# Cross attention: keys copied by bank and split ahead of the queries, first scores issued ahead of the V projection

**Profiler page.** The page is one execution under the profiler, slowest core; times in us unless marked ns, Lnnn a source line. Parts: engine busy times, 40 slices in busy tenths (PEclk is TensorE's granted clock), DMA queues, the critical chain, the costliest instruction groups (busy, mean ns, idle before and its releaser), DMA issues.

```text
span 2742.7 us, 35299 instructions
## 1 busy us (share of the span) xinstructions
PE 2149.9 (78%) x11230; PEld 1426.8 (52%) x11230; DVE 1530.1 (56%) x2281; ACT 1263.8 (46%) x2296; POOL 693.5 (25%) x745
## 2 busy tenths in 40 slices
PE   4437777749999999999999999999999554436881
PEld 2225656526565565655656556565565333235881
DVE  3877676556565665656656466564655367740004
ACT  1236666526565565655656556565565300001220
POOL 1223343323122231222312223122231100003223
PEclk8769999869999999999999999999999876657996
DMA  1000000010010100101001010010100200006882
GB/s 52 0 1 0 0 0 0 0 50 25 25 50 25 47 27 25 50 25 47 28 25 50 25 48 26 25 50 25 49 26 25 80 0 0 0 13 241 299 292 85
DMA packets 75131, 127.51 MB, mean 46 GB/s; under 512 B 7521, under 2 KB 59361, under 8 KB 69217
## 3 DMA queue, kind: packets, MB, share of 16 engines
q1 hardware_dynamic: 66944, 71.65, 8.3%
q0 software_dynamic: 8160, 55.54, 5.7%
HBM read 116.95 MB, written 10.22 MB: 46 GB/s over the span
## 4 chain that ended last, share of the span: by engine, by line
PE 49%; issue 19%; DVE 16%; ACT 8%; DMA 3%; POOL 2%; SPq 1%; DVEq 1%; POOLq 0%; ACTq 0%
PE ps L1347 13%; PE ps L1320 11%; PE ps L1295 8%; PE ps L1398 4%; ACT prob_a L623 3%; PE ps L1510 3%; ACT q_dup L693 3%; DVE q_dup L944 3%; DMA ys<-sorted_y 2%; DVE k_st L954 2%; DVE nmax L921 2%; PE ps L1407 2%; DVE nmax_a L862 2%; PE ps L1258 2%; PE ps L1239 2%
## 5 line engine op out<-in xcount | busy, mean ns | idle before, releaser
L498 POOL TENSOR_SCALAR prob<-prob,rinv 128x1536 f32<-128x1536 f32 x256 | 396.2, 1548 | 1169.1 <-DVE rinv L926 1169.1
L1320 PE MATMUL ps<-k_st,q_dup 128*128 128x512 f32 x1536 | 465.8, 422 | 62.7 <-DVE k_st L954 51.6
L921 DVE TENSOR_REDUCE nmax<-ps 128x1 f32<-128x1536 f32 x256 | 448.0, 1750 | 74.4 <-PE ps L1320 58.3
L674 ACT ACTIVATE prob<-ps,nmax 128x1536 f32<-128x1536 f32 x256 | 394.8, 1542 | 204.7 <-DVE nmax L921 204.7
L1347 PEld LDWEIGHTS ps<-ident,prob 128*128 128x128 f32 x3072 | 362.3, 141 | 188.4 <-issue 100.5
L1347 PE MATMUL ps<-ident,prob 128*128 128x128 f32 x3072 | 445.4, 277 | 10.4 <-ACT probT L685 8.3
L685 ACT ACTIVATE probT<-ps 128x512 f32<-128x512 f32 x512 | 288.5, 595 | 316.3 <-PE ps L1347 316.3
L1398 PE MATMUL ps<-probT,v_b 128*64 128x512 f32 x1536 | 343.8, 597 | 0.3 <-DVE probT L936 0.3
L936 DVE COPY probT<-ps 128x512 f32<-128x512 f32 x256 | 177.0, 692 | 280.4 <-PE ps L1347 280.4
L1320 PEld LDWEIGHTS ps<-k_st,q_dup 128*128 128x128 f32 x1536 | 261.4, 190 | 136.3 <-DVE k_st L954 69.0
L944 DVE SCALAR_TENSOR_TENSOR q_dup<-ps,q_dup 64x512 fp32r<-64x512 f32 x128 | 88.1, 688 | 245.4 <-ACT q_dup L693 242.4
(11 more groups left out here) (195 smaller groups left out, 2906.6 us busy)
## 6 DMA issues: line engine op xcount, KB each, us to landing
memT<-in_ctxT SPq DMA_DIRECT2D x32, 1024.0 KB, 5.6
wq_s<-in_b_wq SPq DMA_DIRECT2D x32, 128.0 KB, 2.1
wk_s<-in_b_wk SPq DMA_DIRECT2D x32, 128.0 KB, 2.3
wm_s<-in_b_wm SPq DMA_DIRECT2D x32, 128.0 KB, 2.5
wv_s<-in_b_wv SPq DMA_DIRECT2D x32, 128.0 KB, 5.5
wo_s<-in_b_wo SPq DMA_DIRECT2D x32, 128.0 KB, 2.0
sorted_y<-zeros SPq DMA_DIRECT2D x1, 2944.0 KB, 11.1
ys<-sorted_y SPq DMA_DIRECT2D x23, 128.0 KB, 2.9
```

Of the source, the lines that this page charges most:

```text
L498: g.tensor_scalar(prob[:, u % NPROB, :], prob[:, u % NPROB, :], rinv[:, u:u + 1], 1.0, ALU.mult, ALU.mult)\
L674: a.activation(prob[:, u % NPROB, :], ps[:, 3 * (u % 2):3 * (u % 2) + 3, :], ACT.Exp, bias=nmax[:, u:u + 1], accum_out=rsum[:, u:u + 1]).t ...
L921: v.tensor_reduce(nmax[:, u:u + 1], ps[:, 3 * (u % 2):3 * (u % 2) + 3, :] .rearrange("p a n -> p (a n)"), AX, ALU.max, negate=True).then_i ...
L1320: last = pe.matmul(ps[:, 3 * (u % 2) + c, :], q_dup[:, h, part, qt * P:(qt + 1) * P], k_st2[:, h, c * 512:(c + 1) * 512], start=part == 0, ...
```

**Starting point.**

- time, median of 3 runs: 2748.79 us (2747.82 to 2753.45)
- profiled execution, its own time: 2744.55 us
- span of the profile: 2742.7 us
- PE busy: 2149.9 us (78%)
- DVE / ACT / POOL busy: 1530.1 / 1263.8 / 693.5 us
- mean granted clock of TensorE, whole span: 0.905
- stretch 600 to 2150 us (cross stage): PE busy: 1461.21 of 1550.00 us

**Reference program.**

```python
q = split_heads(xn @ Wq)                      # 16 heads of 64, 512 rows
k = concat([split(kv[..., :1024]), split(memories @ Wm)])   # 512 + 1024 keys
v = concat([split(kv[..., 1024:]), split(memories @ Wm)])   # the same memory rows
attn = softmax(q @ k.T * 64 ** -0.5)          # 512 x 1536 per head
out = (attn @ v) @ Wo + bo
```

**Patch.** In each turn ACT copies the K and memory projections out bank by bank, between its copies of transposed probabilities, and PE signals each of the three projections on its own. The high part of K for the first head is taken from PSUM and no longer from kv_f, and it goes ahead of the queries, as does the split of K on DVE. The last probT copy of ACT follows the queries. On PE the first scores of the next pair go ahead of its V projection.

```diff
@@ ACT
-                def qk_out(n):
-
+                def kf_out(n, c):
+                    a.wait_ge(b_pk, n * 3 + c + 1 + 1)
+                    a.activation(kv_f[:, c, :], ps[:, c, :], ACT.Copy).then_inc(b_kv, 1)
+
+                def k_high(n):
+                    a.activation(k_st2[0:64, 0, :], ps[0:64, 0:3, :], ACT.Copy).then_inc(b_khi_act, 1)
+
+                def q_out(n):
                     a.wait_ge(b_pq, n + 1 + 1)
                     for h in range(2):
                         for half in range(2):
                             a.activation(q_dup[64 * half:64 * half + 64, h, 0, :], ps[64 * h:64 * h + 64, 3, :],
                                          ACT.Copy, scale=DB ** -0.5).then_inc(b_hi, 1)
-                    a.wait_ge(b_pk, n + 1 + 1)
-                    a.activation(kv_f[:, 0:3, :], ps[:, 0:3, :], ACT.Copy).then_inc(b_kv, 1)
-                    a.wait_ge(b_kv, n + 1 + 1)
-                    a.activation(k_st2[0:64, 0, :], kv_f[0:64, 0:3, :], ACT.Copy).then_inc(b_khi_act, 1)
...
-                    for u in range(UNITS - 3, UNITS):
-                        pt_out(i, u)
+                    for c in range(2):
+                        if following:
+                            kf_out(i + 1, c)
+                        pt_out(i, UNITS - 3, (c + 1,))
                     if following:
-                        qk_out(i + 1)
+                        kf_out(i + 1, 2)
+                    pt_out(i, UNITS - 2)
+                    pt_out(i, UNITS - 1, (1,))
+                    if following:
+                        k_high(i + 1)
+                        q_out(i + 1)
+                    pt_out(i, UNITS - 1, (2,))
                     a.wait_ge(b_out, i + 1 + 1)
                     a.activation(oT[:, :], ps[:, 4, :], ACT.Copy).then_inc(b_o, 1)
...
-                qk_out(0)
+                for c in range(3):
+                    kf_out(0, c)
+                k_high(0)
+                q_out(0)
                 vf_out(0)
@@ DVE: qk_out_dve is cut in two, k_out_dve (K) and q_out_dve (queries), K first
+                def k_out_dve(n):
+
+                    v.wait_ge(b_kv, n * 3 + 3 + 1)
+                    v.tensor_copy(k_st2[64:128, 1, :], kv_f[64:128, 0:3, :].rearrange("p a n -> p (a n)"))\
+                        .then_inc(b_khi_dve, 1)
...
                     if following:
-                        qk_out_dve(i + 1)
+                        k_out_dve(i + 1)
+                        q_out_dve(i + 1)
                         rowmax(i + 1, 0)
@@ PE
-                        project(0, wk_s, own(i + 1))
+                        project(0, wk_s, own(i + 1)).then_inc(b_pk, 1)
                     turn(i, UNITS - 3, (0,))
                     if following:
-                        project(1, wm_s, lambda k: memT[:, k, 0:512])
+                        project(1, wm_s, lambda k: memT[:, k, 0:512]).then_inc(b_pk, 1)
...
                     last.then_inc(b_out, 1)
                     if following:
+                        first_scores(i + 1)
                         project_v(i + 1)
-                        first_scores(i + 1)
```

More of the change, by code:

```diff
@@ L937, in pt_out_dve, with q_out_dve @@
                                   ps[:, 6 + cc % 2, :].rearrange("p (a n) -> p a n", a=4)).then_inc(b_pt_dve, 1)
-                def qk_out_dve(n):
+                def k_out_dve(n):
+                    v.wait_ge(b_kv, n * 3 + 3 + 1)
+                    v.tensor_copy(k_st2[64:128, 1, :], kv_f[64:128, 0:3, :].rearrange("p a n -> p (a n)"))\
+                        .then_inc(b_khi_dve, 1)
+                    for h in (1, 0):
+                        v.wait_ge((b_khi_act, b_khi_dve)[h], n + 1 + 1)
+                        o = 64 * (1 - h)
+                        v.tensor_tensor(k_st2[o:o + 64, h, :], kv_f[64 * h:64 * h + 64, 0:3, :].rearrange("p a n -> p (a n)"),
+                                        cast(k_st2[64 * h:64 * h + 64, h, :]), ALU.subtract).then_inc(b_lo, 1)
+                def q_out_dve(n):
                     v.wait_ge(b_hi, n * 4 + 4 + 1)
@@ L947, in qk_out_dve @@
                                 .then_inc(b_lo, 1)
[L948 to L955, removed]
                 def dve_pair(i, b, following):
@@ L978, in dve_pair @@
                     v.wait_ge(b_x, i + 1 + 1)
-                qk_out_dve(0)
+                k_out_dve(0)
+                q_out_dve(0)
                 rowmax(0, 0)
@@ L1301, in project_k @@
                     pe.wait_ge(b_w, n * 64 + 64 + 1)
-                    project(0, wk_s, own(n))
-                    project(1, wm_s, lambda k: memT[:, k, 0:512])
+                    project(0, wk_s, own(n)).then_inc(b_pk, 1)
+                    project(1, wm_s, lambda k: memT[:, k, 0:512]).then_inc(b_pk, 1)
                     project(2, wm_s, lambda k: memT[:, k, 512:1024]).then_inc(b_pk, 1)
```

**Predicted.** The prediction took PE to bound the cross stage, busy 46.35 of 48.94 us a turn. 31 boundaries x 1.40 us = 43.4 us plus about 1 us at the prologue gave 2748.8 - 44.4 = 2704.4 us, range 2696 to 2719.

**After the run.** The edit saved 2.3% of the run time.

The changed kernel takes 2686.23 us (median of 4 runs, 2685.13 to 2691.25) against 2749.60 us of the kernel before beside it (4 runs, 2747.82 to 2753.45): ratio 0.9771, 95% interval 0.9754 to 0.9788.

The account below looks back on a forecast made before the run.

Parts of the forecast that it names:

- the gap on PE in each turn: Boundary between head pairs: PE idle 1.40 us before the first scores; removing it at 31 boundaries gives 43.4 us.
- the gain at the start of the stage: Prologue of the cross stage: bank copies overlap the projections, worth about 1 us.
- the wait of the first scores for the low part of K: After the V projection ends at 1388.78, first scores wait until 1390.18 for K low on DVE: 1.40 us of PE.
- K copied by bank and K split ahead of the queries: ACT copies K banks (0.60 us each) in idle times; DVE splits K right after its last probT copy, ending near 1429.1.
- the early start of the splits: Boundary: DVE starts at 1424.44, ACT at 1425.3; query low parts end near 1432.2, 3.6 us before the weighting's end.
- V behind the first scores: PE at the boundary: the V projection placed after the next first scores adds nothing.
- The way in which it could have ended slower: K copies delay probT copies between transposes: 0.4 us lost at 31 boundaries, 12 us, 2761 us; slower given 0.03.

**Why the prediction was wrong.**

The main cause of the gain is that the splits of the next pair's K and queries start 4.2 us earlier against PE's work. In the kernel before, ACT sat idle for 3.57 us a turn ahead of its last copy of transposed probabilities, whose transposes PE makes only after 16 matmuls of the weighting of V, and all the splits stood behind that copy. In the turn read they ended at 1390.13 us, while PE had begun the V projection, the last work that it had beside them, at 1386.80 us, and so it waited. With that one copy moved behind the splits in the kernel before, and nothing else changed, a turn fell from 48.87 to 47.19 us, which is all that the full change reaches (47.20 us).

The prediction had the wait and its removal right and two sizes in its sum wrong: the gap on PE in each turn, and the gain at the start of the stage.

- The prediction said that only a gap on PE is worth anything in this stage and that the largest is the wait of the first scores for the low part of K. This held: that wait is gone, PE's busy share of the stage rose from 94% to 97%, and a turn became shorter by just this gap.
- It put the gap at 1.40 us a turn, 43.4 us in all. This is the larger step that failed. 1.40 us is the idle time in the row, from the modelled end of the V projection's last matmul. Starts tell the length: V and first scores started 3.38 us apart, and the four matmuls of V take 1.72 us when something follows at once, so the gap was 1.66 us. From V to the output projection it was 4.87 us before and 3.20 us in the same order without the wait, which says the same. 31 x 1.66 = 51.5 us, and 31 turns became 51.5 us shorter. This is 8.1 of the 19.0 us by which the measured gain (63.4 us) exceeds the forecast one (44.4 us). The Trainium skill, "TensorE: Matmul & The Clock Gate", section "Step-by-step: what each phase is for", says that the drain of one matmul overlaps the filling of the next; the trace agrees, as the four matmuls of V in the changed kernel have a record of 1.88 us and the next group starts 1.72 us after they do.
- It gave the start of the stage about 1 us. This step failed as well. The first scores of all came at 605.70 and not 606.67 us, which looks like a hit, but that is luck: in the changed kernel's profile the stage began 2.5 us later, behind code that is the same. From the query projection to the first scores it was 11.82 us before and 8.39 us after, so the change gave 3.4 us, 2.4 us more than forecast. K ahead of the queries as the only change gave 2.6 us of this.
- Together this is 51.5 + 3.4 = 54.9 us. With it the sum would have given 2693.9 us, also below the range of 2696 to 2719 us. The changed kernel with V projected first again, whose turns are as long, was 53.5 us faster than the kernel before beside it (ratio 0.9806, 0.979 to 0.9822), which agrees.
- It had everything else stay as it was. The remaining 8.5 us of the measured 63.4 lie in code that is the same. Between the two profiles 5.4 us were won behind the last head pair and 2.5 us lost ahead of the stage; run again without a change, the kernel before was 3.0 us shorter behind the last head pair than in its own first profile, and over all variants this part took 569.9 to 581.1 us. The other 5.5 us are nearly all that the median before (2749.60 us) was 5.1 us above its profiled execution and that after 0.3 us below. In two later comparisons the kernel before had medians of 2742.75 and 2743.44 us. So about 55 us belong to the change, and some 8 us are taken to be scatter between executions. What causes that scatter wasn't settled; the routing matmuls of the mixture of experts have a part in it (64 of them took 10.7 us at a mean granted clock of 0.66, or 13.8 us at 0.50).
- It credited the gain to two things, K copied by bank and K split ahead of the queries. Neither was needed for the turns. With K copied whole the turn stayed at 47.20 us. K ahead of the queries as the only change gave 48.01 us, half of the gain, as the splits still started late. The prediction had the early start of the splits in its times but didn't name the moved copy as what made it possible.
- It said that V behind the first scores adds nothing. In the changed kernel this is right (47.20 us with V put back ahead), and on the kernel before alone it is wrong by far: 120.7 us slower.
- The way in which it could have ended slower, K copies holding up the copies between transposes, did not come about: the copies by bank fell into ACT's idle times, and PE's spacing in that part is the same (from the K projection to the weighting 11.03 us before, 1413.52 to 1424.55, and 11.03 us after, 1338.69 to 1349.72).

**What to carry to other kernels.**

Measure a gap on PE from start to start, less what the same matmuls take when they are followed at once; the idle time of the row counts from the modelled end of the last matmul and was short here by 0.26 of 1.66 us, 31 times. Measure the start of a stage from its own first instructions and not from the start of the span, as the same code ahead of it took 582.6 to 589.7 us in eight profiles. When an in-order engine prepares the next stage, look for one instruction ahead of that work which waits for something late: moving that one behind can be worth as much as a rewrite of the preparation. And before work that fills a wait is reordered, end the wait first, as the same swap cost 120.7 us with the wait in place and left the turn at 47.20 us without it.

**What the runs showed of the hardware.**

In the kernel before, an idle time of TensorE of 1.40 us in each turn left the granted clock at 1.00. In the same kernel with the first scores put ahead of the V projection the idle time was 3.32 us, and the granted clock fell to 0.50, which is 1.2 GHz. In the turn read it stayed there for about 6 us of work: six score matmuls took 2.73 us to the start of the next group, where they take 1.49 us at full clock (2.4 GHz), and four V matmuls 3.34 us and not 1.72 us. Lost were 1.6 or 2.9 us a turn beside the wait itself, in alternating turns. "TensorE: Matmul & The Clock Gate" of the Trainium skill, section "What's actually happening", says that the slow state is the default and that activity releases it; the trace agrees that PE came back to 1.00 while it was kept busy at 0.50.
